# Splitting the late expert weights on ScalarE and VectorE, off the last attention groups, with one fill ahead of the last count

## The chip, the cores and the metric

The kernel runs on one core of one Trainium2 chip. The metric is the device time of one execution in microseconds; lower is better.

## What is computed

One pre-norm decoder layer on x of shape (8, 128, 128): causal self-attention with 16 heads, cross-attention over 77 context rows, and a mixture of experts with 8 experts, hidden size 512, top 2, at most 160 rows for each expert and choice:

```python
x = x + attn(layernorm(x), Q, K, V, W)
x = x + xattn(ctx, ctx, layernorm(x), Wk, Wv, bv, Wq, bq, Wo, bo)
x = x + moe(layernorm(x), gate_w, wi_gate, wi_up, wo)
# moe, for choice k of 2: eid = top_k_idx[:, k]; pos = rows of that expert so far (cumsum)
# valid = pos < capacity; disp[eid, pos] += x
# expert_out = (silu(disp @ wi_gate.T) * (disp @ wi_up.T)) @ wo.T
# out += valid * weight_k * expert_out[eid, pos]
```

## The kernel before

The program is written engine by engine, with semaphores set and waited on by hand. Each engine has one queue of instructions, worked off in order, so what is written first stands in front.

**Attention.** 32 groups (8 batches x 4 groups of 4 heads) pass through a software pipeline whose steps `n` every engine loops over (`STEPS`): TensorE makes the scores of group n+1, transposes the weights of n-1 and attends for n-2; VectorE takes the row minima of n+1 (line 779) and the inverse of the sum of n (line 788); ScalarE takes the exponentials of n+1 (line 605); GpSimd normalises group n (line 528).

**The chain of a batch.** When the four groups of a batch are done, a chain of small steps follows for that batch: `za`, `z` (output projection), `stat2`, `rstd2` (on GpSimd), `tr2`, `x1T`, `sc2`, `min2`, `p2`, `trp2`, `p2T`, `o2` (cross-attention), `stat3`, `bn3`, `rstd3`, `tr3`, `x2T`, `lg` (router score), `choice`, `ratio`, `weights`, `pf` (the count of earlier rows of the expert), `wts`, `slots`, `scatter` (rows go to DRAM by an indirect DMA from GpSimd). `PLACE` gives each step its place in quarters of a pipeline step; the last three batches have tables of their own (`PLACE_5` to `PLACE_7`). In one quarter an engine takes the steps of the earlier batch first. `KEEP` names steps of the last batch behind which TensorE runs products that nobody reads (`keep_warm`, line 1088).

**Weights.** Each expert has three blocks of 128 x 512 weights, numbered i = 3e + k. Each is loaded into one of two raw buffers and split into a rounded half (hi) and the rest (lo), so that a product is made of three passes in the faster format (`split_mm`, lines 1046 to 1048). Blocks 0 to 14 (experts 0 to 4) are split in the attention stage, blocks 15 to 22 are the late ones; the last block of expert 7 is used raw. SyncE loads the weights of expert e once the halves of expert e-2 are made.

**Dispatch.** The rows of experts 2 to 7 are read back from DRAM once all batches are scattered (line 400) and transposed (line 1275). For experts 0 and 1 (`FILLED`), the rows of batches 0 to 5 are read back early and transposed by `fill` (line 1096), and those of batches 6 and 7 are added by a product with a one-hot matrix (`fill_batch`, line 1103).

**Expert stage.** 32 steps i, four for each expert. In a step TensorE makes gate and up products, and the down product of step i-3; ScalarE takes silu (line 700), VectorE the product with up (line 1007), ScalarE rounds it (line 707), VectorE makes its low half (line 982). The gate of step i waits until the product of step i-2 is made. `expert_steps` places dispatch, transposes of the output and weighing between the steps.

Of the kernel before, what the change touches and what calls it, by code (L numbers as in the profile page):

```python
# [15 lines left out]
def decoder_layer(nc, x, ctxT, q_w, k_w, v_w, w_w, wkT, wvT, bv, wq, bq, woT, bo, gate_wT,  # L16
# [51 lines left out]
    with ExitStack() as ctx:  # L68
# [179 lines left out]
        def pt_on_act(n):  # L248
# [11 lines left out]
        CHUNKS = 3 * WR  # L260
# [10 lines left out]
        PLACE_5 = dict(PLACE, choice=17, ratio=19, weights=20, slots=21, wts=22, scatter=23)  # L271
        PLACE_6 = dict(PLACE, stat2=4, rstd2=5, tr2=7, x1T=7, sc2=8, min2=10, p2=11, trp2=15, p2T=16, o2=16,
                       stat3=16, bn3=16, rstd3=17, tr3=17, x2T=17, lg=19, choice=19, pf=21, ratio=20, wts=21,
# [3 lines left out]
                       weights=12, slots=13, hot0=14, hot1=16, wts=15, scatter=17)  # L277
# [66 lines left out]
        def _(sp):  # L344
# [45 lines left out]
            load_expert(E - 1)  # L390
# [8 lines left out]
            for e in range(FILLED, E):  # L399
                sp.dma_start(held(e)[0:TILE],  # L400
                             disp[e * SLOTS:(e + 1) * SLOTS, :].rearrange("(p t) r -> p t r", t=NT)) \
                    .then_inc(rows_in[e], 16)
                if e == FILLED:

                    for m in range(FILLED):
                        sp.dma_start(held(m)[0:TILE, :, D:D + 2],
                                     disp[m * SLOTS:(m + 1) * SLOTS, D:D + 2].rearrange("(t p) r -> p t r", t=NT)) \
                            .then_inc(rows_in[m], 16)

# [143 lines left out]
        def _(act):  # L553
# [55 lines left out]

            def chain(n, place):  # L610
                for b, k in chain_at(n, place, ("x1T", "p2", "p2T", "x2T", "ratio")):
                    m = MB[b % 2]
                    if k == "x1T":
                        act.wait_ge(S["x1T_ps"], b + 1)
                        a.copy(x1T[:, :], ps[:, m, 0:T]).then_inc(S["x1T_ok"], 1)
                    elif k == "p2":
                        act.wait_ge(S["s2min_ok"], b + 1)
                        a.activation(p2[:, :], s2_sb[:, :], ACT.Exp, bias=s2min[:, :], scale=-1.0,
                                     accum_out=s2sum[:, :]).then_inc(S["p2_ok"], 1)
                    elif k == "p2T":  # L620
                        act.wait_ge(S["p2T_ps"], b + 1)
                        a.copy(p2T[:, :], ps[0:S2, m, 0:T]).then_inc(S["p2T_ok"], 1)
                    elif k == "x2T":
                        act.wait_ge(S["x2T_ps"], b + 1)
                        a.copy(x2T[:, :], ps[:, m, 0:T]).then_inc(S["x2T_ok"], 1)
                    else:
                        act.wait_ge(S["diff_ok"], b + 1)
                        act.wait_ge(S["rstd3_ok"], b + 1)
                        if b:
                            act.wait_ge(S["wts_ok"], b)  # L630
                        a.activation(ratio[:, :], diff[:, :], ACT.Exp, scale=rstd[:, 1:2]) \
                            .then_inc(S["ratio_ok"], 1)
# [61 lines left out]
            for i in range((E + 2) * FC):  # L694
# [13 lines left out]
                expert_steps(2 * i + 1, (("hi", dispatch_hi), ("out", out_by_d), ("weigh", weigh)))  # L708

# [7 lines left out]
        def _(dve):  # L717
# [115 lines left out]
            def chain_step(b, k):  # L833
# [39 lines left out]
                elif k == "choice":  # L873
                    dve.wait_ge(S["lg_ps"], b + 1)
                    if b:
# [3 lines left out]
                    v.tensor_tensor(diff[:, :], top8[:, 1:2], top8[:, 0:1], ALU.subtract) \  # L879
                        .then_inc(S["diff_ok"], 1)  # L880
# [3 lines left out]
                                    ALU.is_equal).then_inc(S["oh_ok"], 1)  # L884
                elif k == "weights":
# [4 lines left out]
                elif k == "slots":  # L890
# [4 lines left out]
                    v.tensor_tensor(taken[:, :, :], taken[:, :, :], oh[:, :, :], ALU.add) \  # L895
                        .then_inc(S["taken_ok"], 1)
# [18 lines left out]
            def split_hi(i):  # L915
# [4 lines left out]
                if i == 3 * WR:  # L920
                    dve.wait_ge(S["proj_ps"], TURN["t", NTP - 1] + 1)
                if i == 3 * (WR + 1):
                    dve.wait_ge(S["s_ps"], G)
                v.tensor_copy(split_w(0, e, k), w_raw[:, e % 2, k, :]).then_inc(S["w_hi_ok"], 1)

            def split_late(i, parts=("hi", "lo")):

                e, k = divmod(i, 3)
                if "hi" in parts:
                    split_hi(i)  # L930
                if "lo" in parts:
                    dve.wait_ge(S["w_hi_ok"], i + 1)
                    v.tensor_tensor(split_w(1, e, k), w_raw[:, e % 2, k, :], split_w(0, e, k).bitcast(F32),
                                    ALU.subtract).then_inc(S["w_lo_ok"], 1)
# [18 lines left out]
            for n in STEPS:  # L953
# [16 lines left out]
                if n in LATE_CHAIN:  # L970
                    split_late(LATE_CHAIN[n])

# [26 lines left out]
            for i in range(E * FC + 1):  # L999
# [15 lines left out]
                if i in LATE_AT:  # L1015
                    split_late(*LATE_AT[i])
# [13 lines left out]
        def _(pe):  # L1030
# [149 lines left out]
            def chain(n, place):  # L1180
                for b, k in chain_at(n, place, ("za", "z", "tr2", "sc2", "trp2", "o2", "tr3", "lg", "pf")):
# [84 lines left out]
            def dispatch(e):  # L1266

                if e < FILLED:
                    for b in BY_HAND:
# [128 lines left out]
```

## Time and profile before

| | us |
|---|---|
| median of 3 runs | 229.1 (228.47 to 230.94) |
| the profiled execution | 228.84 |
| its span | 226.9 |
| mean granted clock of TensorE, share of full speed | 0.976 |

The span goes from the first to the last instruction that the profile records; the execution's own time is 1.9 us longer. Everything that is read from the trace is in the time of that one execution.

### The profile page before, as it was taken

Reading aid. Unit: us, or ns where it says so; the run is one execution under the profiler, and the core shown is the slowest. Engines: PE = TensorE matmul, PEld = TensorE weight load, DVE = VectorE, ACT = ScalarE, POOL = GpSimd, SP = SyncE. Lnnn points to the kernel's source line nnn. Section 1 sums busy time; section 2 is a strip of 40 time slices with the busy share of each in tenths; the row PEclk is TensorE's granted clock in tenths of the full one; section 3 lists DMA queues with packets and bytes.
Section 4 is the critical chain, followed back from the end, with each engine's and each line's share of the span. In section 5 each row is a group of like instructions: output and inputs, shape, how many; then the busy total and the mean of one; then the engine's idle time right before and its main releaser. Section 6 shows DMA issues by size and latency. Waiting matters only on the chain.

```text
span 226.9 us, 4881 instructions
## 1 busy us (share of the span) xinstructions
PE 204.7 (90%) x1412; PEld 166.9 (74%) x1412; DVE 157.3 (69%) x659; ACT 150.5 (66%) x505; POOL 124.3 (55%) x180
## 2 busy tenths in 40 slices
PE   6789999999999779999999988978899999999860
PEld 6666677787877556787876845667589999999850
DVE  1354875965899698786676899856468887896125
ACT  2458975579979748979969787624257777776300
POOL 2633343557598877975646665674710555565500
PEclk9999999999999999999999999996799999999996
DMA  6999500040404022040000000302124100000044
GB/s 201 348 344 225 157 1 3 0 139 1 143 1 162 3 69 83 15 139 25 4 0 23 3 25 15 128 26 57 38 53 140 31 24 21 27 22 20 21 123 161
DMA packets 16613, 17.15 MB, mean 76 GB/s; under 512 B 2877, under 2 KB 11648, under 8 KB 16588
## 3 DMA queue, kind: packets, MB, share of 16 engines
q1 hardware_dynamic: 14492, 13.81, 20.1%
q0 software_dynamic: 1520, 1.98, 3.0%
q10 hardware_dynamic: 576, 1.05, 1.4%
q8 instruction: 12, 0.20, 0.3%
q14 instruction: 13, 0.11, 0.2%
HBM read 11.94 MB, written 5.15 MB: 75 GB/s over the span
## 4 chain that ended last, share of the span: by engine, by line
PE 66%; DVE 11%; issue 7%; POOL 7%; DMA 5%; ACT 3%; POOLq 1%; DVEq 0%; ACTq 0%
PE ps L1046 10%; PE ps L1116 10%; PE ps L1048 10%; PE ps L1047 10%; PE ps L1143 5%; PE ps L1203 4%; PE ps L1127 4%; DVE s_sb L779 2%; PE ps L1164 2%; DMA x_sb<-x 2%; DMA y_sb<-pairs 2%; PE ps L1039 2%; DMA pairs<-eo,dsp 2%; POOL dispatched_rows L519 2%; POOL p_sb L528 1%
## 5 line engine op out<-in xcount | busy, mean ns | idle before, releaser
L528 POOL TENSOR_TENSOR p_sb<-p_sb,sinv 128x512 f32<-128x512 f32 x32 | 34.1, 1067 | 33.2 <-DVE sinv L788 33.0
L605 ACT ACTIVATE p_sb<-s_sb,smin 128x128 f32<-128x128 f32 x128 | 49.9, 397 | 1.1 <-DVE smin L779 0.9
L1116 PE MATMUL ps<-t_sb,xnT 128*128 128x512 f32 x64 | 34.2, 615 | 1.3 <-ACT t_sb L584 0.8
L779 DVE CUSTOM_DVE_ANT_0 s_sb<-ps,causal 128x128 f32<-128x128 f32 x128 | 29.6, 286 | 6.7 <-PE ps L1116 6.4
L584 ACT COPY t_sb<-ps 128x512 f32<-128x512 f32 x32 | 18.6, 585 | 16.8 <-PE ps L1048 16.2
L1046 PE MATMUL ps<-xnT_lo,A_hi 128*128 128x256 f32 x64 | 28.4, 444 | 0.3 <-ACT t_sb L584 0.3
L605 ACT ACTIVATION_READ_ACCUMULATOR p_sb<-s_sb,smin 128x1 f32 x128 | 24.8, 194 | 0.0
L546 POOL DMA_INDIRECT pairs<-eo,dsp x15 | 15.7, 1046 | 13.7 <-ACT eo L689 10.6
L519 POOL DMA_INDIRECT dispatched_rows<-rows,slot x16 | 16.8, 1050 | 9.5 <-issue 7.6
L1143 PE MATMUL ps<-pT_sb,v_sb 128*64 128x128 f32 x256 | 21.0, 285 | 0.1
L1127 PE MATMUL ps<-ident,p_sb 128*128 128x128 f32 x128 | 19.5, 275 | 0.3 <-POOL p_sb L528 0.2
L476 POOL TENSOR_TENSOR w_lo<-w_raw,w_hi 128x512 fp32r<-128x512 f32 x15 | 19.1, 1274 | 0.0
L1007 DVE TENSOR_TENSOR hT<-ps,sg 128x324 f32<-128x324 f32 x28 | 13.8, 493 | 7.5 <-ACT sg L700 7.3
L707 ACT CAST hT_hi<-hT 128x324 fp32r<-128x324 f32 x28 | 13.0, 466 | 8.2 <-DVE hT L1007 8.0
L1048 PE MATMUL ps<-xnT_hi,A_lo 128*128 128x256 f32 x64 | 18.0, 281 | 0.0
L1047 PE MATMUL ps<-xnT_hi,A_hi 128*128 128x256 f32 x64 | 18.0, 281 | 0.0
L1127 PEld LDWEIGHTS ps<-ident,p_sb 128*128 128x128 f32 x128 | 14.9, 141 | 3.7 <-POOL p_sb L528 2.0
L1046 PEld LDWEIGHTS ps<-xnT_lo,A_hi 128*128 128x128 f32 x64 | 12.1, 189 | 7.1 <-issue 6.6
L1143 PEld LDWEIGHTS ps<-pT_sb,v_sb 128*64 128x64 f32 x256 | 13.3, 136 | 5.2 <-issue 3.5
L1047 PEld LDWEIGHTS ps<-xnT_hi,A_hi 128*128 128x128 f32 x64 | 12.1, 190 | 6.0 <-issue 6.0
L597 ACT COPY pT_sb<-ps 128x512 f32<-128x512 f32 x25 | 14.7, 587 | 2.1 <-PE ps L1127 1.9
L700 ACT ACTIVATE sg<-ps 128x324 f32<-128x324 f32 x32 | 14.1, 441 | 2.7 <-PE ps L1048 2.7
(186 smaller groups left out, 564.5 us busy)
## 6 DMA issues: line engine op xcount, KB each, us to landing
w_raw<-wgT SPq DMA_DIRECT2D x8, 256.0 KB, 2.9
w_raw<-wuT SPq DMA_DIRECT2D x8, 256.0 KB, 3.2
w_raw<-wdT SPq DMA_DIRECT2D x8, 256.0 KB, 3.7
dispatched_rows<-blank SPq DMA_DIRECT2D x3, 438.8 KB
pairs<-blank SPq DMA_DIRECT2D x1, 1024.0 KB, 9.3
dsp<-dispatched_rows SPq DMA_DIRECT2D x6, 164.5 KB
x_sb<-x SPq DMA_DIRECT2D x4, 128.0 KB, 4.4
qw_sb<-q_w ACTq DMA_DIRECT2D x2, 256.0 KB, 4.1
```

The costliest lines, as they stand in the source:

```text
L476: g.tensor_tensor(split_w(1, e, k), w_raw[:, e % 2, k, :], split_w(0, e, k).bitcast(F32), ALU.subtract).then_inc(S["w_lo_ok"], 1)
L519: pool.indirect_dma_start(out=disp, out_offset=bass.IndirectOffsetOnAxis(ap=slot[:, b, c:c + 1], axis=0), in_=rows[:, b % 2, c, :], in_off ...
L528: g.tensor_tensor(p_sb[:, n % 4, :, :], p_sb[:, n % 4, :, :], sinv[:, n % 4, :].unsqueeze(2).to_broadcast([P, GH, T]), ALU.mult) \
L584: a.copy(dst, src).then_inc(S["proj_ok"], 1)
L605: last = a.activation(p_sb[:, n % 4, h, :], s_sb[:, n % 2, h, :], ACT.Exp, bias=smin[:, n % 4, h:h + 1], scale=-1.0, accum_out=ssum[:, n % ...
L779: last = v.tensor_tensor_reduce(out=s_sb[:, n % 2, h, :], in0=ps[:, SC[n % 2], h * T:(h + 1) * T], in1=causal[:, :], scale=1.0, scalar=3e3 ...
L1046: mm(out_ap, w_hi_ap, m_lo_ap, start=start, stop=False)
L1047: mm(out_ap, w_hi_ap, m_hi_ap, start=False, stop=False)
L1048: return mm(out_ap, w_lo_ap, m_hi_ap, start=False, stop=stop)
L1116: mm(ps[:, SC[n % 2], :], xnT[:, b, :], t_sb[:, t:t + GH // TH, :, b % 2, :].rearrange("p a h t -> p (a h) t"), start=True, stop=True).the ...
L1127: last = nc.tensor.transpose(ps[:, PT, j * T:(j + 1) * T], p_sb[:, n % 4, j, :], ident[:, :])
L1143: last = mm(ps[r:r + DV, YB, col:col + T], v_sb[:, b % 2, GH * g + j, :], pT_sb[:, n % 2, j, :], start=True, stop=True)
```

## The change

The late weight blocks are split elsewhere:

- Before, VectorE made both halves of blocks 15, 16 and 17 (expert 5) at the end of pipeline steps 27, 28 and 29 (`LATE_CHAIN`), and those of blocks 18 to 22 in the expert stage, one half at every second step from 4 to 22 (`LATE_AT`). Now ScalarE makes the rounded halves: those of 15, 16 and 17 behind its `x1T`, `p2T` and `x2T` of the last batch, the others behind steps 3, 5, 7, 14 and 17 of the expert stage. VectorE makes the eight low halves behind steps 2, 4, 6, 8, 10, 12, 16 and 19.
- SyncE's load of expert 7's weights moves from its place before the waits for the scatters to behind the loads of the dispatched rows.
- `lg` of the last batch is followed by the fill of expert 0 alone. The fill of expert 1 moves to the dispatch of expert 1, behind gate and up of step 0.
- One warm product fewer after `o2` of the last batch.
- In `choice`, the difference of the two best scores is computed last. In `slots`, the last batch leaves out the sum that no later batch reads.
- Places: for batch 5, `choice`, `ratio` and `wts` are earlier (16, 17, 20); for batch 6, `rstd3` is one quarter later; for batch 7, `wts` is two quarters earlier, ahead of the scatter of batch 6.

```diff
-        KEEP = {30: 1, 31: 1, 'sc2': 3, 'trp2': 1, 'o2': 2, 'tr3': 1}
-        LATE_CHAIN = {27: 3 * WR, 28: 3 * WR + 1, 29: 3 * WR + 2}
-        LATE_AT = {4 + 2 * i: (CHUNKS + len(LATE_CHAIN) + i // 2, (("hi",), ("lo",))[i % 2])
-                   for i in range(2 * (SPLITS - CHUNKS - len(LATE_CHAIN)))}
+        KEEP = {30: 1, 31: 1, 'sc2': 3, 'trp2': 1, 'o2': 1, 'tr3': 1}
+        HI_CHAIN = {'x1T': 3 * WR, 'p2T': 3 * WR + 1, 'x2T': 3 * WR + 2}
+        LO_CHAIN = {}
+        HI_AT = {at: 3 * WR + 3 + i for i, at in enumerate((3, 5, 7, 14, 17))}
+        LO_AT = {at: 3 * WR + i for i, at in enumerate((2, 4, 6, 8, 10, 12, 16, 19))}
-        PLACE_5 = dict(PLACE, choice=17, ratio=19, weights=20, slots=21, wts=22, scatter=23)
+        PLACE_5 = dict(PLACE, weights=20, wts=20, slots=21, scatter=23)
...
-                       stat3=16, bn3=16, rstd3=17, tr3=17, x2T=17, lg=19, choice=19, pf=21, ratio=20, wts=21,
+                       stat3=16, bn3=16, rstd3=18, tr3=17, x2T=17, lg=19, choice=19, pf=21, ratio=20, wts=21,
...
-                       weights=12, slots=13, hot0=14, hot1=16, wts=15, scatter=17)
+                       weights=12, slots=13, hot0=14, hot1=16, wts=13, scatter=17)
...
+            def late_hi(i):
+                e, k = divmod(i, 3)
+                act.wait_ge(w_in[e % 2], 48 * (e // 2 + 1))
+                if i == 3 * WR:
+                    act.wait_ge(S["w_lo_ok"], 3 * WR)
+                    act.wait_ge(S["proj_ps"], TURN["t", NTP - 1] + 1)
+                if i == 3 * (WR + 1):
+                    act.wait_ge(S["s_ps"], G)
+                a.copy(split_w(0, e, k), w_raw[:, e % 2, k, :]).then_inc(S["w_hi_ok"], 1)
...
+                    if b == B - 1 and k in HI_CHAIN:
+                        late_hi(HI_CHAIN[k])
...
+                if i in HI_AT:
+                    late_hi(HI_AT[i])
...
                     if b == B - 1 and k == "lg":
-                        for e in range(FILLED):
-                            fill(e)
+                        fill(0)
...
             def dispatch(e):
                 if e < FILLED:
+                    fill(e)
                     for b in BY_HAND:
                         fill_batch(e, b)
```

## Rows read from the trace of the kernel before

**Rows 1.** The page: busy times, granted clock (tenths, 40 slices).

```profile
PE 204.7 (90%) x1412; PEld 166.9 (74%) x1412; DVE 157.3 (69%) x659; ACT 150.5 (66%) x505; POOL 124.3 (55%) x180
...
PEclk9999999999999999999999999996799999999996
```

**Rows 2.** Busy by stretch: PE, PEld, DVE, ACT, POOL, clock, DMA share, GB/s.

```profile
129.00:144.30 15.30, 13.37 (x99) 8.94 (x97) 14.78 (x68) 11.49 (x45) 8.32 (x10) 1.00 0.19 61
145.00:153.00 8.00, 6.26 (x53) 4.92 (x52) 4.57 (x24) 3.36 (x10) 6.25 (x15) 1.00 0.05 17
153.00:163.00 10.00, 8.50 (x30) 6.18 (x30) 6.32 (x37) 3.19 (x8) 5.82 (x12) 0.66 0.17 47
170.00:210.00 40.00, 40.00 (x281) 39.70 (x280) 32.58 (x78) 30.54 (x84) 18.84 (x18) 1.00 0.14 41
```

**Rows 3.** VectorE's timeline, groups 28 to 31: start, us, operation, [idle, releaser].

```profile
135.36 1.41 DVE L933 TENSOR_TENSOR w_later<-w_raw,w_later 128x512 fp32r<-128x512 f32 x1
```

**Rows 4.** Timeline of GpSimd, the same stretch.

```profile
135.04 1.18 POOL L528 TENSOR_TENSOR p_sb<-p_sb,sinv 128x512 f32<-128x512 f32 x1
```

**Rows 5.** Timeline of TensorE, the same stretch.

```profile
137.09 0.33 PE L1221 MATMUL ps<-ident,x 128*128 128x128 f32 x1 [1.48 <-DVE x L860]
...
145.65 0.60 PE L1127 MATMUL ps<-ident,p_sb 128*128 128x128 f32 x4
```

**Rows 6.** The chain that ended last: start, us, work.

```profile
151.53 0.18 POOL rstd L484
151.80 0.58 POOL rstd L485
...
153.11 0.46 ACT wq_sb L618 x2
...
154.88 0.85 PE ps L1088 x2
...
156.90 2.73 PE ps L1096 x12
...
163.27 0.41 PE ps L1046
```

**Rows 7.** Timeline of VectorE, last batch.

```profile
150.57 0.18 DVE L822 BATCH_NORM_AGGREGATE mv<-stat 128x2 f32<-128x6 f32 x1
...
154.91 0.35 DVE L860 SCALAR_TENSOR_TENSOR x<-ps,s2inv,x 128x128 f32<-128x128 f32 x1 [0.42 <-PE ps L1218]
...
159.70 0.17 DVE L893 TENSOR_TENSOR prod<-ps,oh 128x16 f32<-128x16 f32 x1 [1.44 <-PE ps L1234]
```

**Rows 8.** Halves on lines 640, 924, 933: duration min/median/max in ns.

```profile
L640 ACT CAST vw_hi<-vw_sb x2: 619/620/621, 8.3 to 8.8; 128x512 fp32r<-128x512 f32 x2
L924 DVE CAST w_later<-w_raw x8: 396/417/418, 132.9 to 195.4; 128x512 fp32r<-128x512 f32 x8
L933 DVE TENSOR_TENSOR w_later<-w_raw,w_later x8: 683/684/1409, 133.3 to 198.6; 128x512 fp32r<-128x512 f32 x8
```

**Rows 9.** TensorE's timeline in the expert stage: third dispatch, steps 7, 10.

```profile
169.71 0.44 PE L1275 MATMUL ps<-ident,dsp 108*128 108x108 f32 x3
...
173.14 0.31 PE L1046 MATMUL ps<-dT_lo,w_hi 128*128 128x324 f32 x1
...
177.88 0.32 PE L1046 MATMUL ps<-dT_lo,w_hi 128*128 128x324 f32 x1
```

**Rows 10.** VectorE's timeline in the expert stage: products of steps 5 and 8.

```profile
172.38 0.49 DVE L1007 TENSOR_TENSOR hT<-ps,sg 128x324 f32<-128x324 f32 x1
...
176.59 0.49 DVE L1007 TENSOR_TENSOR hT<-ps,sg 128x324 f32<-128x324 f32 x1 [0.52 <-ACT sg L700]
```

**Rows 11.** Timeline of SyncE's queue, first load of dispatched rows.

```profile
167.01 0.30 SPq L400 DMA_DIRECT2D dsp<-dispatched_rows  x1
```

**Rows 12.** Scatter landings, line 519: all 16, then the last (163.3 to 165).

```profile
DMA to landing us min/median/max: 2.3/2.4/3.7
...
DMA to landing us min/median/max: 3.5/3.5/3.5
```

More of the change, by code:

```diff
@@ L258, in decoder_layer @@
         CHUNK_AT = {FIRST_CHUNK + i: i for i in range(3 * WR)}
-        CHUNKS = 3 * WR
         WARM = (8, 2)
-        KEEP = {30: 1, 31: 1, 'sc2': 3, 'trp2': 1, 'o2': 2, 'tr3': 1}
-        LATE_CHAIN = {27: 3 * WR, 28: 3 * WR + 1, 29: 3 * WR + 2}
-        LATE_AT = {4 + 2 * i: (CHUNKS + len(LATE_CHAIN) + i // 2, (("hi",), ("lo",))[i % 2])
-                   for i in range(2 * (SPLITS - CHUNKS - len(LATE_CHAIN)))}
+        KEEP = {30: 1, 31: 1, 'sc2': 3, 'trp2': 1, 'o2': 1, 'tr3': 1}
[3 more added lines that the diff above has]
+        LO_AT = {at: 3 * WR + i for i, at in enumerate((2, 4, 6, 8, 10, 12, 16, 19))}
         STEPS = range(-1, G + 3 + max(PLACE.values()) // 4)
-        PLACE_5 = dict(PLACE, choice=17, ratio=19, weights=20, slots=21, wts=22, scatter=23)
+        PLACE_5 = dict(PLACE, weights=20, wts=20, slots=21, scatter=23)
         PLACE_6 = dict(PLACE, stat2=4, rstd2=5, tr2=7, x1T=7, sc2=8, min2=10, p2=11, trp2=15, p2T=16, o2=16,
-                       stat3=16, bn3=16, rstd3=17, tr3=17, x2T=17, lg=19, choice=19, pf=21, ratio=20, wts=21,
+                       stat3=16, bn3=16, rstd3=18, tr3=17, x2T=17, lg=19, choice=19, pf=21, ratio=20, wts=21,
                        weights=20, slots=21, xn3=22, hot0=24, hot1=31, scatter=30)
@@ L389, in _ @@
                 load_expert(e)
-            load_expert(E - 1)
             for i in range(2):
@@ L408, in _ @@
                             .then_inc(rows_in[m], 16)
+            load_expert(E - 1)
             for i in range(2):
@@ L878, in chain_step @@
                     dve.wait_ge(S["top_ok"], b + 1)
-                    v.tensor_tensor(diff[:, :], top8[:, 1:2], top8[:, 0:1], ALU.subtract) \
-                        .then_inc(S["diff_ok"], 1)
                     link(v.max_index(idx8[:, :], top8[:, :], ps[:, m, 0:E]))
@@ L884, in chain_step @@
                                     ALU.is_equal).then_inc(S["oh_ok"], 1)
+                    v.tensor_tensor(diff[:, :], top8[:, 1:2], top8[:, 0:1], ALU.subtract) \
+                        .then_inc(S["diff_ok"], 1)
                 elif k == "weights":
@@ L894, in chain_step @@
                                          oh[:, :, :], ALU.mult))
-                    v.tensor_tensor(taken[:, :, :], taken[:, :, :], oh[:, :, :], ALU.add) \
-                        .then_inc(S["taken_ok"], 1)
+                    if b < B - 1:
+                        v.tensor_tensor(taken[:, :, :], taken[:, :, :], oh[:, :, :], ALU.add) \
+                            .then_inc(S["taken_ok"], 1)
                     link(v.tensor_reduce(pos[:, :], prod[:, :, :], axis=AX_X, op=ALU.add))
@@ L918, in split_hi, with late_lo @@
                 dve.wait_ge(w_in[e % 2], 48 * (e // 2 + 1))
[L920 to L923, printed above, removed]
                 v.tensor_copy(split_w(0, e, k), w_raw[:, e % 2, k, :]).then_inc(S["w_hi_ok"], 1)
-            def split_late(i, parts=("hi", "lo")):
+            def late_lo(i):
                 e, k = divmod(i, 3)
[L929 to L934, printed above, removed]
+                dve.wait_ge(S["w_hi_ok"], i + 1)
+                v.tensor_tensor(split_w(1, e, k), w_raw[:, e % 2, k, :], split_w(0, e, k).bitcast(F32),
+                                ALU.subtract).then_inc(S["w_lo_ok"], 1)
             def context(n, place):
@@ L969, in _ @@
                 context(n, 3)
-                if n in LATE_CHAIN:
-                    split_late(LATE_CHAIN[n])
+                if n in LO_CHAIN:
+                    late_lo(LO_CHAIN[n])
             def dispatch_lo(e):
@@ L1014, in _ @@
                     one_hot((i - ONE_HOT_AT) // 2, (i - ONE_HOT_AT) % 2 * (B // 2))
-                if i in LATE_AT:
-                    split_late(*LATE_AT[i])
+                if i in LO_AT:
+                    late_lo(LO_AT[i])
             for i in range(B // 2):
```

## The prediction

> **What bounds the kernel now.** I read the page first: TensorE is busy 90% of the span and the row of granted clocks has one dip before its end, to 6 and 7 tenths, about two thirds in [rows 1]. Then the busy time by stretch [rows 2]. From 170 to 210 us, the expert stage, TensorE is busy all the time at the full level (2.4 GHz): whatever is done there by others is free until it makes TensorE wait. From 129 to 144.3 VectorE is the full one (14.78 of 15.30 us). From 145 to 153 nobody is full: a chain of small steps. From 153 to 163 the mean clock is 0.66, so TensorE ran 6.8 of the 10 us at the 1.2 GHz level. Third, the timelines around these stretches, and fourth the chain that ended last, which goes from GpSimd's rstd2 of the last batch through the twelve fill passes to the first gate product at 163.27 [rows 6]. So the change is to be judged by two times: when the first gate starts, and whether TensorE stays full behind it.
>
> **Part 1, no halves between the last groups.** Three rounded halves and three low halves leave VectorE at groups 28 to 31. A rounded half is 0.42 us; a low half is 0.68 at the median and 1.41 where GpSimd's normalising runs beside it [rows 8], as the one at 135.36 does against 135.04 [rows 3, 4] (two of the three are such). That is 3 x 0.42 + 0.68 + 2 x 1.41 = 4.8 us of a full engine. I do not credit 4.8. The first thing freed is TensorE's transpose of x2 at 137.09, which waited 1.48 us for VectorE [rows 5]; right behind it stand the transposes of group 28, at 137.2. These need GpSimd's normalised block, which runs from 135.04 to 136.22 [rows 4] behind a scatter that the change leaves alone. They can move to 136.2, by 1.0 us and no more. From there TensorE is nearly back to back until the transposes of group 31 at 145.65 [rows 5], so these, and all behind them, move by that 1.0. Bounds: 0 if another queue holds, 2.0 if TensorE has slack that I don't see. I take **1.0 us**.
>
> **Part 2, GpSimd's and ScalarE's order.** The statistics of the last batch are ready at 150.75 [rows 7], but GpSimd starts rstd2 at 151.53 and ends at 152.38 [rows 6]: it had the earlier batches' wts, scatter and rstd3 in front. The change lifts batch 5's wts (three small steps, about 1.1 us) in front of the last normalising and puts rstd3 of batch 6 behind rstd2 of batch 7. So rstd2 ends 0.7 sooner. But rstd3, another pair of about 0.9 us as rstd2's, now comes after it, ScalarE's ratio of batch 6 waits for it, and the exponential of batch 7 is queued behind that ratio on ScalarE: rstd2's end + 0.9 + 0.3. Before, the exponential started at 153.11, 0.7 after rstd2's end [rows 6]; now 1.2 after. The net is 0.7 - 0.5 = **0.2 us**; bounds 0 and 0.7. The wait that takes the place of the queue is ScalarE's, for rstd3.
>
> **Part 3, one warm product fewer.** The two warm products after o2 hold TensorE from 154.88 to 155.73 [rows 6], while x2 is ready at 155.26 [rows 7]. With one, TensorE is free at 155.3. The gain is **0.4 us** at the half level; at the full level the pair would be over in time and the gain 0. The three parts move the last batch's score by 1.6 us.
>
> **Part 4, one fill in front of the last count.** Twelve fill passes take 2.73 us from 156.90 [rows 6], and VectorE stands idle for 1.44 us until the count behind them, at 159.70 [rows 7]. Six passes fewer are 1.36 us. The one-hot choice that the count needs is ready about 0.8 us after the score, the first fill ends 1.2 to 1.4 after it, so the fill still holds and the whole 1.36 comes off. TensorE's own hand-made batches and warm products between the count and the first gate move along. VectorE's dropped sum and the later difference cost 0.1 us at most either way, covered by the fill. I take **1.3 us**. First gate: 163.27 - 1.6 - 1.3 = 160.4.
>
> **Part 5, the second fill goes behind the first gate.** Nothing hides it: ScalarE and VectorE have only one step's work at this point, and the batches of expert 1 wait for it on TensorE, as does the next gate. Six passes are 1.36 us at the half level [rows 6], half of that, **0.7 us**, at the full level; the bounds are these two.
>
> **Part 6, halves on ScalarE and VectorE.** Expert 5's three rounded halves go onto ScalarE in the last batch's chain, behind x1T, p2T and x2T. The cast is 0.62 us [rows 8], and ScalarE has 3.36 busy of 8 and 3.19 of 10 us there [rows 2]: free, at least 1 us each before the next step. The other five stand in the expert stage behind steps 3, 5, 7, 14, 17, between the rounding of one step and the silu of the next: this is ScalarE's own chain (silu, product on VectorE, rounding), which is not covered by its idle time, since the idle time lies inside the chain. Each adds about 0.53 us (two casts start 0.5 apart on line 640 [rows 8]). VectorE loses its rounded halves there and takes eight low halves, from step 2; with a third dispatch's low part at step 4 these add some 0.4 us in all. The chain's late side is then 3 x 0.53 + 0.4 = 2.0 us by step 8. What covers it: the gate of step 7 starts at 173.14 and needs the product of step 5, ready at 172.87: 0.27 us; the gate of step 10 at 177.88 needs that of step 8, ready at 177.08: 0.80 us [rows 9, 10]. So 2.0 - 0.8 = **1.2 us** shows on TensorE. Steps 14 and 17 stand alone and fit into 0.8. Bounds: 0 (if a wait elsewhere gives ScalarE the time) and 5 x 0.53 + 1.0 = 3.7 (all exposed).
> The Trainium skill, ScalarE: Activation LUTs, section "Rules for kernel authors", says of the cheap elementwise operations to use VectorE, not ScalarE. The rows agree on the price of a cast (0.62 against 0.42); going by that rule alone, with every ScalarE cast exposed, the sum would come out 2.5 us higher.
>
> **Part 7, rows of the third expert.** GpSimd's wts of the last batch now goes ahead of the scatter of batch 6. It has to wait for the ratio, which comes 0.5 us later than before as the difference is computed last. Before, the scatter of batch 6 filled that time; now GpSimd idles about 1.3 us, so the last scatter is about 1.0 us later against the score. Before, the load of the third expert's rows was issued at 167.01 [rows 11], 10.1 us behind the start of the fill at 156.90, and the transposes that use it ran at 169.71 unhindered [rows 9], 6.4 behind the first gate. Now the load goes out at 167.01 - 1.6 + 1.0 = 166.4, and lands about 2.2 us later (at most 169.71 - 167.01 = 2.7), 168.6; with a last scatter that lands in 2.4 rather than 3.5 us [rows 12], 167.5. TensorE wants it at 160.4 + 6.4 + 0.7 = 167.5. A stall of 0 to 1.1 us, in which ScalarE and VectorE catch up: it stands in the place of part 6's 1.2, not beside it. The load of expert 7's weights leaves its early place at SyncE for one behind these loads; its halves are made from step 14 on, over ten steps of 1.5 us behind: nothing.
>
> **Sum.** -1.0 - 0.2 - 0.4 - 1.3 + 0.7 + 1.2 = -1.0 us. The profiled execution took 228.84 us (1.9 around the span of 226.9), so 227.8; the median of the runs shown is 0.3 above that execution, and I predict **228.1 us**, no change that can be told: about 1% (2.3 us) is what a measurement of this kernel can separate from none.
>
> **The rivals.** *Room on ScalarE* (0.26): the casts fall in waits for the rows of part 7 that come early enough, or TensorE's slack is larger, so part 6 is 0, and part 1 gives 1.5. For it: ScalarE has 9.5 of 40 us idle in the stage [rows 2]. Against: the 0.27 us of step 7. Time 228.1 - 1.2 - 0.5 = 226.4. *The clock stays up* (0.08): the last batch's chain is denser and the dip goes. The first fill would be 0.7 us shorter, the batches and warm products behind it 0.8, the small products of the chain 0.5, and part 3's 0.4 falls away: 226.5, if the rows of part 7 don't take it back. *The clock comes back late* (0.13), the case on the other side. Before, the half level ended inside the stretch to 163 [rows 2], ahead of the first gate, after TensorE had run from 154.88 through warm products, fill and batches almost without a break. The change takes a warm product and six passes out of that run and brings the gate to 160.4. Each us of the expert stage's full-level work that is done at the half level costs 1 us; between first gate and third dispatch nearly 7 us of such work stand (five steps of six products of 0.15, the fill, the batches). If half of it runs low, that is +3.4 and the time 231.5; it decides from 3.3 us of such work on. The Trainium skill, TensorE: Matmul & The Clock Gate, Part 1, says "the default state is throttled, and activity releases the throttle", which is the rule behind this rival; the dip in the chain of small steps agrees. *All casts exposed or rows late* (0.06): part 6 at its 3.7, or the rows a further 2 us late: 230.6. *The change doesn't do what it says*: that the halves do not leave the last groups is excluded by the diff; that they leave without moving group 31 is part 1 at 0, 229.1, inside the forecast's case.
>
> **How the numbers follow.** The forecast has 0.47. Faster by over 1% (below 226.8): the first two rivals, 0.34. Slower by over 1% (above 231.4): the late clock and the upper part of the exposed case, 0.15. Within: 0.51. The range goes from 225.4 (part 6 at 0, part 1 at 2.0, a little of the clock) to 231.2.
>
> **What would show it.** Transposes of group 31 near 144.6 (if 143.6, part 1 was too small). Last batch's exponential near 151.9, right behind ScalarE's ratio. The count's product near 156.8, VectorE waiting little before it. First gate at 160.4 with clock 1.0. ScalarE's casts behind steps 3, 5, 7 and TensorE waiting at gates 7 to 10 for the product, 1.2 us in all, or at the third dispatch for the rows. I would be wrong if the half level reaches past the first gate, if TensorE shows no wait in the expert stage, or if a GpSimd queue holds group 31.

## The result, and the profile after

The changed kernel took 230.86 us at the median of 20 runs, against 229.38 us for the kernel before in as many runs beside it. The ratio is 1.0048, 95% interval 1.0025 to 1.0071: slower by 0.6 to 1.6 us. Medians are of all executions; the ratios leave out the few that took over 1.5% longer than the fastest of their kernel. Forecast were 228.1 us and a gain of 1.0. The profiled execution took 231.25 us (span 229.1), 2.4 more than that of before.

The page of the changed kernel: busy times, granted clock, and the head of the chain that ended last.

```profile
PE 205.3 (90%) x1411; PEld 165.7 (72%) x1411; DVE 153.3 (67%) x650; ACT 153.3 (67%) x513; POOL 123.1 (54%) x180
...
PEclk9999999999999999999999999985799999999996
...
PE 56%; DVE 13%; issue 9%; ACT 9%; DMA 6%; POOL 5%; POOLq 1%; SPq 1%; ACTq 0%; DVEq 0%
```

The dip of the clock is deeper (8, 5, 7 where 6, 7 stood [rows 1]), and on the chain that ended last ScalarE now has 9% where it had 3%, as this line of before's page has it:

```profile
PE 66%; DVE 11%; issue 7%; POOL 7%; DMA 5%; ACT 3%; POOLq 1%; DVEq 0%; ACTq 0%
```

The stretches of the changed kernel, columns as in [rows 2]:

```profile
129.00:144.30 15.30, 14.26 (x109) 9.73 (x109) 12.08 (x65) 12.13 (x48) 10.42 (x17) 1.00 0.04 11
145.00:153.00 8.00, 6.01 (x45) 4.48 (x43) 5.03 (x28) 3.33 (x12) 3.55 (x9) 1.00 0.21 59
153.00:163.00 10.00, 8.83 (x31) 6.90 (x31) 5.06 (x26) 3.43 (x7) 6.67 (x12) 0.52 0.08 25
163.00:170.00 7.00, 7.00 (x42) 6.22 (x42) 3.70 (x8) 3.71 (x10) 0.43 (x1) 0.96 0.50 149
170.00:210.00 40.00, 38.60 (x260) 36.57 (x259) 31.55 (x72) 30.20 (x85) 17.58 (x17) 1.00 0.13 40
```

From 129 to 144.3 VectorE has room (12.08 us busy, before 14.78) and TensorE is the full one. From 153 to 163 the mean clock is 0.52. From 170 to 210 TensorE is no longer full: 38.60 of 40 us. TensorE's timeline has the marks of the prediction: transposes of group 31, start of the fill, first gate, third dispatch.

```profile
143.55 0.60 PE L1137 MATMUL ps<-ident,p_sb 128*128 128x128 f32 x4
...
153.98 1.59 PE L1106 MATMUL ps<-ident,dsp_filled 108*128 108x108 f32 x6
...
159.88 0.64 PE L1056 MATMUL ps<-dT_lo,w_hi 128*128 128x324 f32 x1 [1.05 <-DVE dT_lo L986]
...
168.69 0.44 PE L1285 MATMUL ps<-ident,dsp 108*128 108x108 f32 x3
```

All marks, from the first score product on (13.95 us before, 13.32 after), carry an offset of 0.6 us that comes from the start of the kernel. I take it off: the transposes of group 31 [rows 5] are 1.5 us earlier, the fill (156.75, after 153.98) 2.1, the first gate [rows 6] 2.8, and the third dispatch [rows 9] only 0.4. From there the last output transposes (209.70, after 211.66) are 2.6 later. So a head start of 2.8 us is lost twice: 2.4 between first gate and third dispatch, 3.0 behind it. Windows of 0.2 us show the half level from 153.4 to 163.6, over the first gate, where before it went from 154.6 to 161.4.

The waits of TensorE from 158 to 215 us (total, times, longest), after and then before; the one for `dT_lo` is ahead of the first gate, the other two of the changed kernel are behind the third dispatch:

```profile
PE ps L1056 <- DVE dT_lo L986: 1.0, 1, 1.0
PE ps L1327 <- ACT oT L688: 1.0, 2, 0.5
PE ps L1056 <- DVE hT L1017: 0.2, 1, 0.2
```

```profile
PE ps L1046 <- DVE dT_lo L976: 1.0, 1, 1.0
PE ps L1351 <- issue: 0.6, 1, 0.6
```

ScalarE's timeline around the cast behind step 5, with VectorE's product that waits for it:

```profile
172.73 0.46 ACT L721 CAST hT_hi<-hT 128x324 fp32r<-128x324 f32 x1 [1.01 <-DVE hT L1017]
173.10 0.62 ACT L620 CAST w_later<-w_raw 128x512 fp32r<-128x512 f32 x1
173.62 0.43 ACT L714 ACTIVATE sg<-ps 128x324 f32<-128x324 f32 x1
173.95 0.42 ACT L688 COPY oT<-ps 128x324 f32<-128x324 f32 x1
```

```profile
174.09 0.50 DVE L1017 TENSOR_TENSOR hT<-ps,sg 128x324 f32<-128x324 f32 x1 [0.99 <-ACT sg L714]
```

The silu (line 714) starts 0.89 us behind the rounding, where it was 0.37 before; the product waits for it, and the copy of the output (oT), queued behind that silu, is what TensorE waits for. In the tail, GpSimd and ScalarE show the swapped rstd steps:

```profile
148.72 0.23 POOL L485 TENSOR_SCALAR rstd<-mv 128x1 f32<-128x1 f32 x1 [2.42 <-DVE mv L838]
...
149.60 0.21 POOL L485 TENSOR_SCALAR rstd<-mv 128x1 f32<-128x1 f32 x1
```

```profile
150.54 0.29 ACT L643 ACTIVATE ratio<-diff,rstd 128x1 f32<-128x1 f32 x1 [1.25 <-DVE diff L899]
150.74 0.35 ACT L630 ACTIVATE wq_sb<-wvT_sb,s2min 128x77 f32<-128x77 f32 x1
```

GpSimd sat idle for 2.42 us, then made rstd2 and rstd3; the exponential of the last batch (line 630) starts right behind the ratio, which waited for rstd3. (The profile names `diff`, but that was done at 149.59, and rstd3 only at 150.46.) SyncE's queue, first load of dispatched rows and the load of expert 7's weights:

```profile
163.84 0.30 SPq L400 DMA_DIRECT2D dsp<-dispatched_rows  x1
...
175.66 0.36 SPq L372 DMA_DIRECT2D w_raw<-wgT  x1
```

### The profile page after: what moved, and what is told of

It is laid out like the page before. It is cut to its first block, busy times and chain, and to the rows that moved or that the text cites. A ratio compares the mean times of both kernels' runs of the same rounds, so it can differ in the third digit from the quotient of the medians.

```text
span 229.1 us, 4878 instructions
## 1 busy us (share of the span) xinstructions
PE 205.3 (90%) x1411; PEld 165.7 (72%) x1411; DVE 153.3 (67%) x650; ACT 153.3 (67%) x513; POOL 123.1 (54%) x180
## 4 chain that ended last, share of the span: by engine, by line
PE 56%; DVE 13%; issue 9%; ACT 9%; DMA 6%; POOL 5%; POOLq 1%; SPq 1%; ACTq 0%; DVEq 0%
PE ps L1126 10%; PE ps L1056 7%; PE ps L1058 6%; PE ps L1057 6%; PE ps L1153 6%; PE ps L1212 5%; PE ps L1137 5%; DVE hT L1017 3%; DMA vw_sb<-v_w 3%; ACT sg L714 2%; PE ps L1174 2%; POOL dispatched_rows L520 2%; DMA pairs<-eo,dsp 2%; PE ps L1113 2%; DMA y_sb<-pairs 2%
```

## The experiments

Ratios are to the kernel before, run beside each on the same chip. "Half" is how long TensorE's clock was at the half level in the chain of the last batch and behind it, in the profiled execution; "head" is the time from first gate to third dispatch, "stage" from third dispatch to the last output transposes. All in us. The last three columns are those of one execution of each kernel.

Two theories are tried first. Theory 1: the casts on ScalarE in the expert stage cost the time. Theory 2: the late return of the clock does.

| kernel | median | ratio (95%) | half | head | stage |
|---|---|---|---|---|---|
| before | 229.38 | 1 | 6.8 | 6.44 | 39.99 |
| changed | 230.86 | 1.0048 (1.0025 to 1.0071) | 10.2 | 8.81 | 42.97 |
| 1 casts behind silu | 228.29 | 0.9947 (0.9912 to 0.9982) | 10.2 | 8.69 | 40.32 |
| 2 casts on VectorE | 227.73 | 0.9928 (0.9895 to 0.9961) | 3.4 | 7.26 | 40.74 |
| 3 both fills in front | 229.73 | 0.9991 (0.9956 to 1.0025) | 6.8 | 6.42 | 42.96 |
| 4 halves back between groups | 231.37 | 1.0088 (1.0053 to 1.0124) | 6.8 | 7.10 | 42.47 |
| 5 as 1, two warm products | 226.69 | 0.9877 (0.9822 to 0.9933) | 6.8 | 7.31 | 40.34 |
| 6 as 1 and 3 | 227.11 | 0.9883 (0.9843 to 0.9923) | 6.8 | 6.43 | 40.31 |
| 7 as 1, rstd3 back | 227.11 | 0.9843 (0.9763 to 0.9924) | 6.8 | 7.15 | 40.26 |
| 8 as 1, wts back | 226.70 | 0.9895 (0.9826 to 0.9965) | 6.8 | 7.10 | 40.30 |
| 9 as 1, six warm products | 225.55 | 0.9838 (0.9793 to 0.9883) | none | 7.57 | 39.92 |
| 10 as 1, no warm products | 228.38 | 0.9965 (0.9935 to 0.9995) | 13.7 | 9.83 | 40.30 |
| 11 steps of 1, place of changed | 228.42 | 0.9956 (0.9921 to 0.9991) | 3.4 | 8.75 | 41.82 |
| 12 as 9, rstd3 back | 225.04 | 0.9815 (0.9790 to 0.9841) | none | 7.64 | 39.88 |
| 13 changed, six warm products | 227.64 | 0.9938 (0.9914 to 0.9961) | none | 7.60 | 42.47 |
| 14 before, six warm products | 226.62 | 0.9883 (0.9850 to 0.9916) | none | 7.00 | 39.89 |

**1. Casts behind silu.**

```diff
-        HI_AT = {at: 3 * WR + 3 + i for i, at in enumerate((3, 5, 7, 14, 17))}
-        LO_AT = {at: 3 * WR + i for i, at in enumerate((2, 4, 6, 8, 10, 12, 16, 19))}
+        HI_AT = {at: 3 * WR + 3 + i for i, at in enumerate((5, 9, 13, 17, 21))}
+        LO_AT = {at: 3 * WR + i for i, at in enumerate((2, 4, 6, 8, 10, 14, 18, 22))}
 # ScalarE, one step
+                if i in HI_AT:
+                    late_hi(HI_AT[i])
                 expert_steps(2 * i, ...)
...
                 expert_steps(2 * i + 1, ...)
-                if i in HI_AT:
-                    late_hi(HI_AT[i])
```

> Theory 1 (the casts): in the changed kernel ScalarE's five casts stand between a step's rounding and the next silu, on ScalarE's own chain, and cost TensorE the 3.0 us by which the span from the third dispatch to the last output transposes grew (139.99 before, 142.97 after, counted from 169.71 to 209.70 and from 168.69 to 211.66). Here each cast stands behind the silu of steps 5, 9, 13, 17, 21, where ScalarE waits for VectorE's product anyway and has nothing else in that place. Expected: the stretch falls back to 40.0 to 40.5, and the time to about 2.7 us under the changed kernel, 0.990 to 0.995 of the kernel before. Theory 2 (the clock): nearly all of the loss is the half level reaching into the first steps; then this gives under 1 us against the changed kernel, and the stretch stays above 42.

The stage fell by 2.65 us to 40.32 and the time by 1.0%. ScalarE's timeline of this kernel at step 5:

```profile
171.53 0.43 ACT L714 ACTIVATE sg<-ps 128x324 f32<-128x324 f32 x1
171.87 0.61 ACT L620 CAST w_later<-w_raw 128x512 fp32r<-128x512 f32 x1
172.97 0.46 ACT L723 CAST hT_hi<-hT 128x324 fp32r<-128x324 f32 x1 [0.49 <-DVE hT L1017]
```

The cast stands behind the silu, and the rounding at 172.97 has still 0.49 us of waiting for the product ahead of it: the cast is paid out of that wait. The half level was as long as in the changed kernel, so this gain owes nothing to it. SyncE's later load of expert 7's weights is still in this kernel, so it is not what made the stage longer. With the stage only 0.33 us above before's, the kernel with all other moves of the change is 0.5% or 1.2 us faster than the kernel before.

**2. Casts on VectorE.** ScalarE's five casts of the stage are undone; the rest stays.

```diff
-        HI_AT = {at: 3 * WR + 3 + i for i, at in enumerate((3, 5, 7, 14, 17))}
+        HI_AT = {}   # VectorE: hi of blocks 18 to 22 at steps 8, 12, 16, 19, 22,
+                     # lo of 15 to 17 at 2, 4, 6 and of 18 to 22 at 10, 14, 17, 20, 24
```

> Only the ScalarE casts of the expert stage are undone: blocks 18 to 22 are rounded on VectorE again, at steps 8 to 22, beside three low halves at steps 2, 4, 6. Theory 1: the stretch from third dispatch to last output transposes is 40.0 to 40.5 us as before the change, and the ratio to the kernel before is 0.990 to 0.996, as in the run with the casts behind silu; if VectorE's own 0.61 us low halves at 2, 4, 6 are what stalls TensorE, it stays near 41.5. Theory 2: no change against the changed kernel, 1.00 to 1.005.

Stage 40.74, 0.24 above the expected range, ratio 0.9928: in the main as theory 1 has it. Its interval and that of run 1 overlap: on which engine the casts run made no difference that shows, while where and at which steps they stand in ScalarE's queue did (run 11 tells these two apart, in the stage).

**3. Both fills in front.**

```diff
-'o2': 1        +'o2': 2
-                        fill(0)
+                        for e in range(FILLED):
+                            fill(e)
 # dispatch(e) of experts 0 and 1
-                    fill(e)
```

> Only the TensorE edits are undone: two warm products behind o2 and both fills in front of the last count; the rest is the changed kernel. Theory 2: the half level ends ahead of the first gate again, the first gate comes 1.7 us later (about 161.6 against 159.9), but gate and up of step 0, the fill and the hand-made batches run at the full level, so the third dispatch comes no later than 168.7 and the time is equal or up to 1.5 us less. Theory 1: the casts cost their 3.0 us all the same; stretch from third dispatch to last output transposes about 43.0, time within 1 us of the changed kernel. If the clock does not depend on this TensorE work, the half level reaches into the first steps here as well and the time is 1 to 2 us more.

First gate 161.74, third dispatch 168.16, stage 42.96, 1.3 us (0.6%) less than the changed kernel: both theories hold, each for its part. The casts cost the same here, and the half level ended before the first gate. Over its executions the mean clock was 0.974 to 0.994; in ten of the 17 compared ones of the changed kernel it was 0.969 or 0.970.

**4. Halves back between the groups.** `LO_CHAIN = {27: 15, 28: 16, 29: 17}` with both halves on VectorE, `HI_CHAIN = {}`; five low halves are left in the expert stage.

> Only the three pairs of halves of expert 5 go back to VectorE between groups 28 and 31, with all else as in the changed kernel. By the two traces this part gave 1.5 us at the transposes of group 31 (145.65 to 143.55, of which 0.6 is an offset that is there from the start of the span). Expected: these transposes 1.5 us later, the last batch's score 1 to 1.5 us later, and the time 0.5 to 1.5 us above the changed kernel unless the clock comes back earlier; three low halves fewer in the expert stage take 0.3 to 0.5 us off there. If the attention part is worth nothing, the time is equal to the changed kernel or less.

From the first score product on, the transposes of group 31 come at 131.84 us, in the changed kernel at 130.23 and before at 131.70: this part is worth 1.6 us there. The time is 0.9 us (0.4%) above the changed kernel, which the two intervals just do not separate; its half level was shorter, too (6.8 against 10.2 us).

**5 to 8, on top of run 1.** 5: `keep_warm(2)` behind the last `fill_batch(0, B - 1)`. 6: with the edit of 3. 7: `rstd3=17` for batch 6. 8: `wts=15` for batch 7.

> The kernel with the casts behind silu, and two warm products more behind the last hand-made batch, where TensorE stands idle for 1.05 us until the first gate. Its mean granted clock was 0.967 in most runs and 0.983 in some, and the latter were about 1.4 us shorter. Theory 2 (the clock comes back by TensorE's work in this stretch): more runs have the higher clock, and the median falls by up to 1.4 us, ratio 0.989 to 0.994. Rival (the return does not depend on so little work): the clocks are spread as before, ratio 0.994 to 0.997; the two products take 0.86 us at the half level and hide in the idle time, or delay the first gate by 0.2 at most.

> The casts behind silu and the TensorE edits undone (two warm products behind o2, both fills in front of the last count): the two repairs together. On the changed kernel they gave 2.3 us and 1.3 us each for itself. If the costs add: about 3.6 us under the changed kernel, ratio 0.989 to 0.991, with a half level of 6.8 us or less and a stretch from third dispatch to last output transposes near 40.3. If the clock's gain was the casts' (a later start of the stage that a stall hides anyway): ratio 0.994 to 0.997.

> The casts behind silu and rstd3 of batch 6 again ahead of rstd2 of batch 7 on GpSimd. In the changed kernel's trace GpSimd was idle for 2.42 us ahead of rstd2 at 148.72, while the statistics for rstd3 were there at 147.8; ScalarE's ratio, and behind it the exponential of the last batch, waited until 150.54. My step (the edit takes back 0.5 of its own gain): the exponential comes 0.4 to 0.8 us sooner against the last batch's statistics, the time falls by that or stays. Rival: rstd2 is now 0.1 to 0.9 later and the exponential no sooner: no difference to the run without it, within 0.3%.

> The casts behind silu and the last batch's wts again behind the scatter of batch 6. Part 7 of the prediction: with wts ahead, GpSimd idles 0.92 us for the ratio and the last scatter comes 1 us later; so here the load of the third expert's rows is issued up to 1 us sooner. If the rows were on the path at the third dispatch, the time falls by up to 1 us; the trace shows no wait there, so I expect no change, within 0.3% of the run without it.

5 and 6 gave 0.7% and 0.6% under run 1 (1.5 us), as much as theory 2 expects at its best; in 5 the mean clock of the runs was 0.971 to 0.982, in run 1 mostly 0.967. With 6 the two repairs add up: 1.0 and 0.6% are 1.6, measured from 1.0048 to 0.9883 it is 1.65. In 7 the exponential starts 1.74 us behind the last batch's statistics instead of 2.11, but the interval of four runs spans 1.6% and the half level lay elsewhere, so its ratio tells nothing yet. In 8 the ratio of 0.9895 is 0.5% below run 1 where I expected 0.3% at most, but its interval (four runs) holds both, and its mean clocks were higher (0.974 to 0.983). The load of the third expert's rows goes out 10.13 us behind the start of the fill; with wts ahead, in run 1, 9.88. The last scatter does start 0.6 us sooner (6.81 us behind the fill, in run 1 7.42), but it lands 3.3 us after its start and not 2.5, so nothing of it reaches the load; why the landing differs, I did not find.

**9. More warm products, 10. none.** 9 is run 5 with `keep_warm(4)` behind the count of batch 6. 10 is run 1 with `KEEP` at 0 for sc2, trp2, o2, tr3 and `WARM = (8, 0)`.

> The casts behind silu, two warm products behind the last hand-made batch, and four more behind the count of batch 6, where TensorE stood idle for 1.17 us in the chain of the last batch. If the fall of the clock comes from the idle time of this chain and its return from the work that follows: the half level is absent or at most 6.8 us long in the profile, the mean clock is 0.98 or more in most runs, the median falls by 0.5 to 1.5 us against the run with the two products alone, ratio 0.980 to 0.988. If 0.94 us of work in a chain this sparse changes nothing: ratio 0.986 to 0.992, clock spread as with the two products alone.

> The suspected cost enlarged: the casts behind silu and no warm product at all from the last batch's sc2 on (eight fewer: 3, 1, 1, 1 and 2). By the TensorE work theory the clock falls earlier or comes back later, half level 10 us and longer, reaching over the first steps in nearly every run; mean clock 0.955 to 0.967, ratio 1.000 to 1.01. If that work does not matter, the chain loses some products in front of its steps and the time is 0 to 0.7 us less than with them, ratio 0.991 to 0.995.

The two stretches of the tail, of 9 and then of 10 (with one more stretch behind it):

```profile
145.00:153.00 8.00, 7.17 (x55) 5.27 (x55) 4.62 (x26) 3.92 (x13) 4.39 (x9) 1.00 0.22 59
153.00:163.00 10.00, 8.33 (x45) 6.01 (x45) 5.64 (x28) 4.23 (x10) 6.22 (x11) 1.00 0.07 22
```

```profile
145.00:153.00 8.00, 5.32 (x46) 4.14 (x46) 4.68 (x26) 3.87 (x13) 4.45 (x9) 1.00 0.21 59
153.00:163.00 10.00, 7.77 (x26) 5.39 (x26) 5.23 (x27) 3.72 (x8) 5.64 (x11) 0.52 0.07 21
163.00:170.00 7.00, 7.00 (x32) 6.07 (x32) 2.78 (x7) 2.50 (x7) 1.46 (x2) 0.71 0.42 113
```

In 9 TensorE was busy for 7.17 of the 8 us ahead of 153, and the level is full throughout; in 10 it was busy for 5.32 of them, and the level falls and is back only at about 167. The mean clock was 0.984 to 0.992 in the compared runs of 9 and 0.960 to 0.968 in all runs of 10. The time of 9 fell by 1.1% against run 1 for all six products; against run 5, which has two of them, it fell by 0.4%, and those intervals overlap. That of 10 missed what I expected: 0.9965, 0.2% above run 1. Against run 1 its head is 1.1 us longer, but nothing more; I did not separate what the chain won by standing behind fewer products.

**11. Same steps, place of the changed kernel.**

> The ScalarE casts at the same steps as in the run with casts behind silu (5, 9, 13, 17, 21), with the same low halves, but in the changed kernel's place, behind the rounding. It tells the place from the crowding at steps 3, 5, 7. By the prediction's slack (0.8 us at a gate against 0.53 for a single cast) single casts cost nothing: stretch from third dispatch to last output transposes 40.3 us, ratio 0.992 to 0.997. If the place is what costs, as the 1.0 us that came with steps 14 and 17 in the changed kernel suggests (0.5 each): stretch 41.5 to 43, ratio 0.999 to 1.006.

Stage 41.82, between the two: against run 1, with the same casts at the same steps, the place costs 1.5 us of the stage. In the time it does not show: the ratio, 0.9956 against 0.9947, lies in the range that I had given for casts that cost nothing. The half level of run 11 was 3.4 us and not 10.2, and its third dispatch came 1.2 us sooner (counted from the first score product), so that nearly all of the 1.5 was made good; the time alone cannot tell the place from the clock. The 1.5 is not spread evenly. The time from one dispatch to the next shows it, from the third (step 4) to the eighth (step 24):

| from dispatch at step | 4 | 8 | 12 | 16 | 20 |
|---|---|---|---|---|---|
| before | 6.11 | 5.97 | 5.99 | 5.98 | 5.98 |
| changed | 7.44 | 6.54 | 6.03 | 7.02 | 5.98 |
| run 4 | 6.94 | 6.54 | 6.02 | 7.03 | 5.97 |
| run 11 | 6.90 | 6.54 | 6.09 | 6.06 | 6.09 |
| run 1 | 6.42 | 5.99 | 5.98 | 5.99 | 5.98 |

In run 11 the casts behind steps 13, 17 and 21 cost 0.1 us each, as my slack argument has it, and those behind 5 and 9 cost 0.5 and 0.6 against run 1 (0.8 and 0.6 against before). At steps 4 and 8 VectorE makes the dispatch's low part and a late low half, so that the product of the next step is late already when the cast comes. VectorE's timeline of run 11 at step 4 and the product of step 5:

```profile
169.87 0.49 DVE L986 TENSOR_TENSOR dT_lo<-ps,dT_hi 128x324 fp32r<-128x324 f32 x1
170.27 0.68 DVE L943 TENSOR_TENSOR w_later<-w_raw,w_later 128x512 fp32r<-128x512 f32 x1
170.87 0.49 DVE L1017 TENSOR_TENSOR hT<-ps,sg 128x324 f32<-128x324 f32 x1
```

The silu of step 5 started at 169.95, the product 0.92 us behind it; in run 4, which has no late low half at step 4, it starts 0.47 behind. In the changed kernel the cast behind 14 is free, and that behind 17, with a low half at 16 beside the dispatch's, costs 1.0. But a late low half is not the only way to use up the slack: run 4 has none at steps 2, 4 and 6, and with casts behind 3, 5 and 7 its first interval is still 0.8 us longer than before's. So casts two steps apart can use it up as well.

**12 to 14, at a steady clock.** 12 is run 9 with `rstd3=17`. 13 and 14 are the changed kernel and the kernel before, with the six warm products of run 9.

> The fastest kernel so far (casts behind silu, four and two warm products more) with rstd3 of batch 6 again ahead of rstd2 of batch 7. Step of the prediction: the swap costs ScalarE's ratio, and the exponential behind it, 0.4 us. If the exponential is on the path, the last batch's score comes 0.3 to 0.4 us sooner and the time falls by up to 0.4 us, as far as the rows of the third expert, for which TensorE already waited 0.34 us, let it: ratio 0.981 to 0.984. Rival: VectorE or the rows take its place, no difference.

> The changed kernel as it is, with the four and two warm products more. If these keep the full level through the last batch's chain here too, what is left between it and the same kernel with the casts behind silu (ratio 0.9838) is the cost of the casts' place and crowding without the clock: 2.6 us, ratio 0.993 to 0.997, with a stretch from third dispatch to last output transposes near 42.9. If the clock's cost and the casts' overlap, it is under 0.992.

> The kernel before, with the same four and two warm products more. It tells what they are worth without the change: if the full level holds, the twelve fill passes run in 1.4 us instead of 2.7 and the batches behind them in half, and the time falls by 1.5 to 2.5 us, ratio 0.989 to 0.993; the changed kernel with them then shows what its moves give against this. If before's chain, with VectorE's halves in it, keeps too little TensorE work, the half level stays and the ratio is 0.997 to 1.003.

With the full level held, the changed kernel is 0.55% or 1.3 us slower than the kernel before (0.9938 against 0.9883), just as without (0.5%). The casts' place and crowding is 0.9938 - 0.9838 = 1.0%, 2.3 us, in the time, and 2.55 in the stage. All other moves of the change together gain 0.9883 - 0.9838 = 0.45%, 1.0 us; the intervals of 9 and 14 overlap, so this gain rests on the traces as well, in which the third dispatch of 9 comes 1.5 us sooner than that of 14. ScalarE's timeline in 12, ratio and exponential:

```profile
150.23 0.29 ACT L643 ACTIVATE ratio<-diff,rstd 128x1 f32<-128x1 f32 x1 [0.33 <-DVE diff L899]
150.99 0.36 ACT L630 ACTIVATE wq_sb<-wvT_sb,s2min 128x77 f32<-128x77 f32 x1 [0.46 <-DVE s2min L868]
```

The exponential no longer stands right behind the ratio but waits for VectorE's minimum, 0.37 us sooner against the statistics; the fill comes 0.37 sooner behind the transposes of group 31 (9.87, before 10.24), and the ratio falls from 0.9838 to 0.9815, which the intervals don't separate. The waits of TensorE at the third dispatch, in 13 and in 14:

```profile
PE ps L1287 <- DMA dsp<-dispatched_rows: 0.3, 1, 0.3
```

```profile
PE ps L1277 <- DMA dsp<-dispatched_rows: 0.4, 1, 0.4
```

## Why the prediction was wrong

The direction was wrong, and the step that failed is part 6: the 0.8 us of slack that it took off the casts' lateness was not there. The time lay within the range, near its upper end. The clock, in parts 4 and 5, was wrong as well. With signs as in the forecast's sum, forecast and measured (one execution of each kernel, offset taken off):

| step | forecast | measured |
|---|---|---|
| 1 halves leave the last groups | -1.0 | -1.5 |
| 2 order on GpSimd and ScalarE | -0.2 | -0.25 |
| 3 one warm product fewer | -0.4 | -0.4 |
| 4 one fill before the count | -1.3 | -0.6 |
| 5 second fill behind the gate | +0.7 | +2.4 |
| 6 halves in the expert stage | +1.2 | +3.0 |
| sum | -1.0 | +2.6 |

**Part 1** named the right wall for group 28: its transposes moved by 1.15 us and waited for GpSimd (0.40 us idle). The 1.0 was too small because TensorE was not back to back behind it: the transposes of group 29 (139.88 before, 137.83 after) had waited for GpSimd's next block, too, and gave another 0.3 (run 4: 1.6 us in all).

**Part 2** holds, with the wait at the place it was expected: the exponential 2.11 us behind the statistics, 2.36 before. Run 12 shows that the swap of rstd3 takes back 0.37. **Part 3** holds in the trace (exponential to fill 3.64 before, 3.24 after).

**Parts 4 and 5** had the right work and took the wrong clock for it. In the trace, 1.3 us of fill went from the front of the count, but the last hand-made batch, which before ran at the full level (0.7 us), now ran at the half level (1.28). Behind the first gate gate, up, fill and the first of the batches ran at the half level as well, until 163.6. That is the late-clock rival (0.13), at two thirds of its price: 0.7 + 1.7 us in the profiled execution. The prediction's own sign for it, a half level past the first gate, was there. But it does not explain the net result. The kernel before pays for its own half level nearly as much: full level throughout is worth 1.2% to it (run 14) and 1.1% to the changed kernel (run 13). I had taken before's half level as a given against which the fills save 1.3 us; at a steady clock first gate and third dispatch come only 2.0 and 1.4 us sooner (13 against 14). The 0.6 between them is what the second fill costs behind the gate at the full level, forecast 0.7.

**Part 6** is the term that decides. Its mechanism, casts on ScalarE's own chain that TensorE then waits for, was right, its size was not: 1.2 forecast, 3.0 in the trace, 2.3 to 2.75 in time (runs 1 and 2 against the changed kernel, 13 against 9). Between third and fifth dispatch, where casts stand behind 3, 5 and 7, it is 1.9 us against the 1.2; behind step 17, which I held to be free, 1.04. Two things failed. The 1.2 was a lateness of 2.0 less a slack of 0.8; the 1.9 measured is nearly all of that lateness, so the slack covered almost nothing. I had taken it from step 10, although the gate of step 7 had only 0.27, and did not ask what VectorE has in the step before the cast: where a dispatch's low part and a late low half stand there (steps 4, 8, 16), or where casts follow two steps apart (3, 5, 7 in run 4), the slack is spent; a single cast without them is free or nearly so (step 14; 13, 17 and 21 in run 11). And I looked at the gates alone: behind steps 5 and 17 the copy of the output is queued behind the delayed silu, and TensorE waits for that copy, 0.5 us twice.

**Part 7** had its bounds right and its middle wrong. Against the start of the fill, the last scatter began 0.74 us later (forecast 1.0), but it landed in 2.4 us, not 3.5, and the load went out 9.86 us behind the fill, before 10.26 (the fill's first pass starts at 156.75; the prediction counted from 156.90). At the clock of the changed kernel the rows were no wait; at the steady clock TensorE waits for them at the third dispatch in both kernels (0.3 and 0.4 us), so they take nothing from one that they don't take from the other.

The Trainium skill, ScalarE: Activation LUTs, "Rules for kernel authors", says of `relu`, `max`, `min`, `add` and `mul`: "Use VectorE, not ScalarE". For the casts of this kernel the rows point the same way (0.42 us on VectorE, 0.62 on ScalarE), but the ratios do not tell the engines apart: 0.9928 on VectorE and 0.9947 on ScalarE behind the silu. The Trainium skill, TensorE: Matmul & The Clock Gate, Part 1, says that activity releases the throttle. Runs 9 and 10 agree: with six products more the mean clock was 0.984 to 0.992, with eight fewer than in run 1 0.960 to 0.968.

What stays open: how often the half level comes at which length is not fixed by the kernel's text. Runs 1 and 2 are the same up to the first gate, and their profiled executions had 10.2 and 3.4 us. The single terms 4 and 5 are therefore those of one execution. That the half level ended before the first gate in run 3 is also one execution's; for the median there stand the mean clocks. How the 1.0 us of the moves at a steady clock divides among parts 1 to 5 was not tried part by part.

## What to carry to other kernels

On an engine that is part of a latency chain, place extra work between issuing one's own result and waiting for the answer, not between the answer and the next result: the same five casts cost 2.3 us where the change put them and next to nothing behind the silu of steps further apart; in the stage, the place alone was worth 1.5 us. Before an idle share is counted as room, ask whether it lies in front of a wait for one's own chain, and who else stands in the queue behind. Where TensorE's clock dips in a chain of small steps, hold it first and tune then; otherwise each move is priced by a clock that it changes. The fastest version (run 12) holds the clock, has the casts behind silu and rstd3 back in its place, and takes 225.04 us, 0.9815 of the kernel before.

## What was not expected of the hardware

Four warm products of about 0.24 us, put in an idle 1.17 us at 150 us, kept the full level for the whole chain (run 9, mean clock 0.984 to 0.992, against 0.971 to 0.982 in run 5, which lacks only these four). Yet TensorE had been busy for three quarters of that stretch in the changed kernel, without them (6.01 of 8 us), and never idle for longer than 1.2 us, and its clock fell. Six warm products that nobody reads made the kernel before 1.2% faster. Among the compared runs of the changed kernel, those with a mean clock of 0.976 to 0.985 took 228.6 to 229.7 us, those with 0.969 or 0.970 took 230.4 to 231.6.
